# Output projections finished tile by tile, values projected first, first heads loaded inside the projection stage

### What does this kernel compute?

```python
x = x + cross_attention(layernorm(x), ctx)          # ends in: ctx_out @ Wo + bo
x = x + self_attention(layernorm(x))                # below; ends in: out @ wo
x = x + experts(layernorm(x))

def self_attention(x):                              # H = 32, HK = 8, HD = 32
    q = (x @ wq).reshape(Bb, Ll, H, HD).transpose(0, 2, 1, 3)
    k = jnp.repeat((x @ wk).reshape(Bb, Ll, HK, HD), n_rep, axis=2).transpose(0, 2, 1, 3)
    v = jnp.repeat((x @ wv).reshape(Bb, Ll, HK, HD), n_rep, axis=2).transpose(0, 2, 1, 3)
    scores = jnp.einsum('bhqd,bhkd->bhqk', q, k) / jnp.float32(np.sqrt(HD))
    attn = jax.nn.softmax(scores + amask[None, None, :, :], axis=-1)
    return jnp.einsum('bhqk,bhkd->bqhd', attn, v).reshape(Bb, Ll, Dm) @ wo
```

### Which lines change?

`project_and_norm`: the products of the first four weight row blocks keep their order; those of the last four go token tile by token tile, so that one tile's two banks end before the next tile's. VectorE adds, takes the statistics of and normalises a tile as soon as it ends. The transposes go tile by tile into the tile's own two banks, tiles 0 and 1 after the products of tiles 2 and 3; VectorE splits the transposed tile m - 1 after it has normalised tile m. The splits of weights and of the cross attention's result are issued row block by row block, one of weights and two of the result in turn. `project_qkv`: the values are split, multiplied and stored first, then the two key blocks, then the queries. The buffers and loads of a head group are made ahead of it (`heads_of_a_group`), and the first two groups are loaded at its end, each behind one of the last two stores. The mask is still built in `self_attention`.

```diff
...
                         act.wait_ge(multiplied, k - W + 1)
                     nc.scalar.activation(w_hi[:, k % W, :], w_raw[k], ACT.Copy).then_inc(hi_ready, 1)
 
-                for k in range(W):
+                for k in range(DK):
                     w_high(k)
-                for k in range(DK):
-                    if combine:
-                        nc.scalar.activation(keep["a_hi"][:, k, :], sums[:, k, :], ACT.Copy).then_inc(a_hi_ready, 1)
-                    if W <= k + 2 < DK:
-                        w_high(k + 2)
-                for k in range(DK):
-                    act.wait_ge(turned, k + 1)
-                    nc.scalar.activation(xt_hi[:, k, :], bank[k][:], ACT.Copy).then_inc(t_hi_ready, 1)
+                    if combine and k < W:
+                        for a in (2 * k, 2 * k + 1):
+                            nc.scalar.activation(keep["a_hi"][:, a, :], sums[:, a, :], ACT.Copy).then_inc(a_hi_ready, 1)
+                for n in range(2 * TM):
+                    m, h = divmod(n, 2)
+                    act.wait_ge(turned, n + 1)
+                    nc.scalar.activation(xt_hi[:, 4 * h:4 * h + 4, m * P:(m + 1) * P], bank[n][:, :].rearrange("p (k t) -> p k t", t=P), ACT.Copy).then_inc(t_hi_ready, 1)
 
             @block.vector
             def _(dve):
                     dve.wait_ge(a_hi_ready, k + 1)
                     nc.vector.tensor_tensor(keep["a_lo"][:, k, :], sums[:, k, :], keep["a_hi"][:, k, :].bitcast(F32), ALU.subtract).then_inc(a_lo_ready, 1)
 
-                for k in range(W):
+                def normalise(m):
+                    dve.wait_ge(rstd_ready, m + 1)
+                    nc.vector.tensor_scalar(xn[:, m, :], x[:, m, :], means[:, m, 0:1], rstd[:, m:m + 1], ALU.subtract, ALU.mult).then_inc(xn_ready, 1)
+
+                def turned_low(m):
+                    for h in range(2):
+                        n = 2 * m + h
+                        dve.wait_ge(t_hi_ready, n + 1)
+                        part = (slice(None), slice(4 * h, 4 * h + 4), slice(m * P, (m + 1) * P))
+                        nc.vector.tensor_tensor(xt_lo[part], bank[n][:, :].rearrange("p (k t) -> p k t", t=P), xt_hi[part].bitcast(F32), ALU.subtract).then_inc(t_lo_ready, 1)
+
+                for k in range(DK):
                     w_low(k)
-                for k in range(DK):
-                    if combine:
-                        a_low(k)
-                    if W <= k + 2 < DK:
-                        w_low(k + 2)
+                    if combine and k < W:
+                        a_low(2 * k)
+                        a_low(2 * k + 1)
+                    if bias is not None and k == W - 1:
+                        dve.wait_ge(in_bias, 32)
+                        for m in range(TM):
+                            nc.vector.tensor_tensor(x[:, m, :], x[:, m, :], bias_row[:], ALU.add).then_inc(biased, 1)
                 if bias is not None:
-                    dve.wait_ge(in_bias, 32)
-                if bias is not None:
-                    for m in range(TM):
-                        nc.vector.tensor_tensor(x[:, m, :], x[:, m, :], bias_row[:], ALU.add).then_inc(biased, 1)
                     dve.wait_ge(biased, TM)
                 for m in range(TM):
                     for h in range(2):
                     nc.vector.bn_aggr(means[:, m, :], stats[:, m, :, :]).then_inc(mean_ready, 1)
                     dve.wait_ge(mean_ready, m + 1)
                     nc.vector.tensor_scalar(var[:, m:m + 1], means[:, m, 1:2], 1e-5, None, ALU.add).then_inc(var_ready, 1)
-                for m in range(TM):
-                    dve.wait_ge(rstd_ready, m + 1)
-                    nc.vector.tensor_scalar(xn[:, m, :], x[:, m, :], means[:, m, 0:1], rstd[:, m:m + 1], ALU.subtract, ALU.mult).then_inc(xn_ready, 1)
-                for k in range(DK):
-                    dve.wait_ge(t_hi_ready, k + 1)
-                    nc.vector.tensor_tensor(xt_lo[:, k, :], bank[k][:], xt_hi[:, k, :].bitcast(F32), ALU.subtract).then_inc(t_lo_ready, 1)
+                    normalise(m)
+                    if m >= 1:
+                        turned_low(m - 1)
+                turned_low(TM - 1)
 
             @block.tensor
             def _(pe):
-                for k in range(DK):
+                def product(k, n):
+                    m, h = divmod(n, 2)
+                    for a, (s, w) in enumerate([("a_hi", w_hi), ("a_hi", w_lo), ("a_lo", w_hi)]):
+                        last = nc.tensor.matmul(bank[n][:], keep[s][:, k, m * P:(m + 1) * P], w[:, k % W, h * 512:(h + 1) * 512],
+                                                start=(k == 0 and a == 0), stop=(k == DK - 1 and a == 2))
+                    return last
+
+                def turn(m):
+                    pe.wait_ge(x_ready, 2 * m + 2)
+                    pe.wait_ge(xn_ready, m + 1)
+                    for h in range(2):
+                        for a in range(4):
+                            last = nc.tensor.transpose(bank[2 * m + h][:, a * P:(a + 1) * P], xn[:, m, (4 * h + a) * P:(4 * h + a + 1) * P], keep["identity"][:])
+                        last.then_inc(turned, 1)
+
+                for k in range(W):
                     pe.wait_ge(lo_ready, k + 1)
                     if combine:
                         pe.wait_ge(a_lo_ready, k + 1)
                     for n in range(2 * TM):
-                        m, h = divmod(n, 2)
-                        for a, (s, w) in enumerate([("a_hi", w_hi), ("a_hi", w_lo), ("a_lo", w_hi)]):
-                            last = nc.tensor.matmul(bank[n][:], keep[s][:, k, m * P:(m + 1) * P], w[:, k % W, h * 512:(h + 1) * 512],
-                                                    start=(k == 0 and a == 0), stop=(k == DK - 1 and a == 2))
-                        if k == DK - 1:
-                            last.then_inc(banked, 1)
-                    if k < DK - 1:
-                        last.then_inc(multiplied, 1)
-
-                pe.wait_ge(x_ready, 2 * TM)
-                pe.wait_ge(xn_ready, TM)
-                for k in range(DK):
-                    for m in range(TM):
-                        last = nc.tensor.transpose(bank[k][:, m * P:(m + 1) * P], xn[:, m, k * P:(k + 1) * P], keep["identity"][:])
-                    last.then_inc(turned, 1)
+                        last = product(k, n)
+                    last.then_inc(multiplied, 1)
+                for m in range(TM):
+                    for k in range(W, DK):
+                        if m == 0:
+                            pe.wait_ge(lo_ready, k + 1)
+                            if combine:
+                                pe.wait_ge(a_lo_ready, k + 1)
+                        for h in range(2):
+                            last = product(k, 2 * m + h)
+                            if k == DK - 1:
+                                last.then_inc(banked, 1)
+                    if m >= 2:
+                        turn(m - 2)
+                turn(TM - 2)
+                turn(TM - 1)
...
+def heads_of_a_group(nc, keep, ctx):
...
+    keep["load_qk"], keep["load_v"] = load_qk, load_v
...
-        v_out = sb("v_out", [P, TM, SKV * SD])
+        v_out = keep["sums"][:, 0:2, :].rearrange("p k (m n) -> p (k m) n", n=SKV * SD)
...
-                with sp.Fori(0, BLOCKS // 2 - 1) as i:
+                def load_w(i, b):
+                    sp.wait_ge(hi_ready, 2 * i + b + 1)
+                    sp.wait_ge(lo_ready, 2 * i + b + 1)
+                    sp.dma_start(w_raw[:, b, :, :], io["wqk"][bass.ds(2 * i + b, 1), :, :, :].rearrange("o p k n -> p (o k) n")).then_inc(in_w[b], 16)
+
+                for b in range(2):
+                    load_w(0, b)
+                    store(sp, b, QB + b, b + 1)
+                sp.wait_ge(v_taken, TM)
+                sp.dma_start(keep["v_dram"].rearrange("m p n -> p m n"), v_out).then_inc(v_stored, 16)
+                with sp.Fori(1, BLOCKS // 2 - 1) as i:
                     for b in range(2):
-
-                        sp.wait_ge(hi_ready, 2 * i + b + 1)
-                        sp.wait_ge(lo_ready, 2 * i + b + 1)
-                        sp.dma_start(w_raw[:, b, :, :], io["wqk"][bass.ds(2 * i + b + 2, 1), :, :, :].rearrange("o p k n -> p (o k) n")).then_inc(in_w[b], 16)
-                        store(sp, b, 2 * i + b, 2 * i + b + 1)
+                        load_w(i, b)
+                        store(sp, b, 2 * i + b - 2, 2 * i + b + 1)
+                sp.wait_ge(v_stored, 16)
                 for b in range(2):
-                    store(sp, b, BLOCKS - 2 + b, BLOCKS - 1 + b)
-                sp.wait_ge(v_taken, TM)
-                sp.dma_start(keep["v_dram"].rearrange("m p n -> p m n"), v_out[:]).then_inc(v_stored, 16)
+                    sp.wait_ge(stored[b], 32 * 3)
+                for b in range(2):
+                    store(sp, b, QB - 2 + b, BLOCKS - 1 + b)
+                    keep["load_qk"](sp, b, b)
+                    keep["load_v"](sp, b, b)
                 for b in range(2):
```

(66 more changed lines are left out.)

### What did one profiled run look like?

How to read it: one execution, slowest core, us unless ns; L and a number is a source line. 1 busy time by engine, 2 the same in 40 slices (tenths; PEclk the granted TensorE clock), 3 DMA queues, 4 the chain that set the end, 5 groups by cost and what they waited for, 6 DMA issues and landing times. The chain is left out here.

```text
span 2753.3 us, 35590 instructions
## 1 busy us (share of the span) xinstructions
PE 2532.0 (92%) x13416; PEld 1745.3 (63%) x13416; DVE 1590.3 (58%) x1590; ACT 1465.2 (53%) x2181; POOL 276.6 (10%) x189
## 2 busy tenths in 40 slices
PE   6799999999999799999999999977788789999993
PEld 4678777777777344444444444456665578888882
DVE  6643332323322467677676776755375548888884
ACT  2422222222222687877877888732374227877781
POOL 3011321213131100000000000000000020000002
PEclk9899999999999899999999999989898899999996
DMA  5434545454544545653333333312631167877414
GB/s 223 141 123 136 162 151 162 150 157 153 165 149 138 202 143 198 191 176 123 115 117 120 114 121 115 96 69 86 180 81 44 47 257 285 343 294 272 161 62 176
DMA packets 194746, 426.74 MB, mean 155 GB/s; under 512 B 19264, under 2 KB 95712, under 8 KB 192032
## 3 DMA queue, kind: packets, MB, share of 16 engines
q1 hardware_dynamic: 180464, 374.50, 41.3%
q0 software_dynamic: 14128, 50.12, 4.8%
HBM read 341.20 MB, written 154.14 MB: 180 GB/s over the span
## 5 line engine op out<-in xcount | busy, mean ns | idle before, releaser
L1022 ACT ACTIVATE a_e<-a_score,guard,rstd_all 128x512 f32<-128x512 f32 x1024 | 713.4, 777 | 199.3 <-PE a_score L1107 199.3
L1121 PE MATMUL a_acc<-a_e,a_v_in 128*64 128x512 f32 x2048 | 495.3, 604 | 0.0
L1107 PE MATMUL a_score<-a_q,a_k_in 64*128 64x512 f32 x3072 | 427.0, 410 | 16.2 <-DMA a_k_in<-k_scratch 16.2
L1107 PEld LDWEIGHTS a_score<-a_q,a_k_in 64*128 64x128 f32 x3072 | 270.1, 185 | 270.2 <-ACT a_e L1022 206.1
L721 ACT ACTIVATE sums<-c_kp,bias_k 128x512 fp32r<-128x512 f32 x128 | 88.2, 689 | 533.0 <-PE c_kp L873 533.0
L1042 DVE TENSOR_TENSOR x_now<-x_now,a_e 128x2048 f32<-128x2048 f32 x120 | 274.6, 2290 | 122.3 <-ACT a_e L1022 122.2
L1042 DVE TENSOR_TENSOR a_e_more<-a_e_more,a_e 128x2048 f32<-128x2048 f32 x120 | 274.4, 2289 | 115.1 <-ACT a_e L1022 115.0
L784 DVE SCALAR_TENSOR_TENSOR sums<-c_kp,bias_k,sums 128x512 fp32r<-128x512 f32 x128 | 96.1, 751 | 404.1 <-ACT x_now L724 403.8
L1121 PEld LDWEIGHTS a_acc<-a_e,a_v_in 128*64 128x64 f32 x2048 | 124.8, 136 | 239.6 <-issue 166.0
L697 POOL TENSOR_TENSOR rstd_all<-c_var,c_power 128x64 f32<-128x64 f32 x16 | 168.8, 10549 | 616.5 <-DVE c_var L807 616.5
L873 PE MATMUL c_kp<-c_c_hi,c_wk_hi 128*128 128x512 f32 x512 | 204.2, 399 | 10.9 <-DVE c_c_lo L777 7.9
(11 more groups left out here) (358 smaller groups left out, 4110.2 us busy)
## 6 DMA issues: line engine op xcount, KB each, us to landing
k_scratch<-sums SPq DMA_DIRECT2D x128, 512.0 KB, 2.6
a_k_in<-k_scratch SPq DMA_DIRECT2D x128, 512.0 KB, 3.6
q_t<-in_gate_up_dram SPq DMA_DIRECT2D x64, 768.0 KB, 5.2
w_raw_next<-in_gate_up_dram SPq DMA_DIRECT2D x64, 768.0 KB
w_raw_next<-in_down_dram SPq DMA_DIRECT2D x96, 512.0 KB
vc_scratch<-w_raw_next SPq DMA_DIRECT2D x64, 512.0 KB, 4.2
a_v_in<-vc_scratch SPq DMA_DIRECT2D x128, 256.0 KB, 2.7
c_raw<-in_ctx_t_dram SPq DMA_DIRECT2D x16, 1024.0 KB
```

The source lines that it names most:

```text
L1022: nc.scalar.activation(e[:, b, j, i, :], score[j][t % BANKS][:], ACT.Exp, bias=keep["guard"][:, 2 * p + j, masked:masked + 1], scale=keep[ ...
L1107: last = nc.tensor.matmul(score[j][t % BANKS][:], k_in[rows, b, kh, i * P:(i + 1) * P], q[rows, p % 2, part, :], start=(a == 0), stop=(a = ...
L1121: last = nc.tensor.matmul(acc[p % 2][rows, :], v_in[:, b, i, rows], e[:, g % 2, j, i, :], start=(chunk == 0 and i == 0), stop=(chunk == ST ...
```

### What were the times without the change?

| before | us |
|---|---|
| time, median of 3 runs | 2751.13 |
| profiled execution, span | 2755.04, 2753.3 |
| TensorE busy, share of the span | 92% |
| last product of cross attention ends, first product of `xo_` begins | 1810.0, 1822.60 |
| `xo_`: products end, transposes begin | 1869.2, 1880.02 |
| `xo_`: one tile's two adds and statistics on VectorE, start to start | 3.07 |
| `xo_`: last split of `xt_lo` ends, first product of `project_qkv` begins | 1887.26, 1889.93 |
| `project_qkv`: ScalarE's `v_hi` runs | 1889.47 to 1891.36 |
| `project_qkv`: its first matmuls begin 0.43 apart, from about 1893.7 on 0.227 apart | |
| `project_qkv`: last low part of a query/key block ends, value products run | 1947.59, 1946.07 to 1957.74 |
| first scores of self attention begin | 1970.16 |
| `so_`: first add begins, last split of `xt_lo` ends | 2154.55, 2177.30 |

### What was predicted before the run?

TensorE was taken as busy 92% of the span, with the change acting in the stretches where it is not. 3.5 + 6.6 + 6.6 - 2.0 + 3.8 = 18.5 us less gave 2733 us, range 2725 to 2742.

### Did it help?

Run time went down by 0.52%.

The changed kernel took 2737.89 us (median of four runs, 2733.57 to 2740.93) against 2752.05 for the kernel before on the same chip (also four runs): a ratio of 0.9948, with a 95% interval of 0.9931 to 0.9965. Timed once more, beside the projections alone, it took 2732.13 us (five runs, 2731.25 to 2733.99) against 2751.67, a ratio of 0.9931 (0.9917 to 0.9944). The profile shown first is of the first timing, with a span of 2739.2 us; its execution took 2740.93 us, the longest of the four.

A forecast was written before the change was run, and what follows sets the result against it.

The forecast's parts named there:

- Start of the first projection: Start of `xo_`: one low part of weights instead of four ahead of the sums' low part; about 3.5 of 12.6 us go.
- The tail of each projection: Ends of `xo_` and `so_`: only the tail of tiles 2 and 3 stays; each ends about 6.6 us earlier.
- About 2 us lost at the start of the next stage: Start of `project_qkv`: the value split precedes the first product in place of one weight block's; about 2 us lost.
- The gap ahead of the first scores: End of `project_qkv`: the 12.4 us key load wait goes, a chain of about 8.6 us replaces it; 3.8 us gained.
- The way to slower: Both projections: TensorE stays slow through the second half, costing 39 us, ending about 2772 us; slower given 0.03.

### Why was the prediction right, and where a term was mis-sized?

The forecast was 18.5 us less, 2733 us. The kernel took 2737.9 us in the timing of the forecast, 14.2 less than the kernel before, and 2732.1 us when it was timed again, 19.5 less. **The gain comes from the two output projections**: with the new projections alone, and everything else as before, the kernel took 2732.9 and 2733.3 us in two timings, 18 to 19 us less than before, which is all that the whole change brings. The two parts of the new projections, the order of the splits and the work tile by tile, were not run apart; their shares are read from the stages. With the query/key/value part and the early loads alone it took 2753.2 us against 2751.8, a ratio of 1.0005 (0.9996 to 1.0015), which is nothing.

That the sum comes within 1 us of the second timing is in part luck. Its terms gave 16.7 us to the projections (3.5, 6.6 and 6.6) and 1.8 to the other half (3.8 gained, 2.0 lost). The projections alone gave 18.9 and 18.4, and the other half alone nothing that could be measured: one miss makes up for the other.

- *Start of the first projection, 3.5 us, since one weight split instead of four stands ahead of the first product.* Right: TensorE's idle time there went from 12.60 to 9.20 us in all profiles with the new order.
- *The tail of each projection 6.6 us shorter.* Right, mechanism and size. From first product to last split, the first projection took 64.66 us before and 57.95 after, 6.7 less; TensorE's granted clock stood at 0.50 for the first 5.9 and 6.1 us of it. The second took 64.75 and 57.12, 7.6 less, with 6.2 and 4.3 us at 0.50; 1.9 us less at half the pace are worth about 0.9, by estimate, which leaves 6.7 here too. The order of work is the one followed through: VectorE makes the low part of transposed tile 1 ahead of tile 3's statistics, and the tail from the end of tile 2's products to the last split took 16.9 us. Up to 1.5 us more came off the first in other profiles, where TensorE's clock rose earlier at the start of the stage (after 2.8 us in that of the second timing).
- *About 2 us lost at the start of the next stage, where the larger value split comes first.* Right: 2.67 us became 4.59.
- *The gap ahead of the first scores 3.8 us shorter, from 12.4 to 8.6.* This is the mis-sized term. It read 11.56 us in the profile of the first timing, 10.28 in that of the second. The sum counted the issues behind the last product, the engines' meeting and the mask, and has no term for the landing of the last store, which the stage waits for before it ends. It would need none if the store landed 2.3 us after its issue, as before. It is issued behind the loads of the first head group, though, and landed after 7.9 and 6.7 us, so the stage waited for it once all was issued, for 3.0 and 1.8 us. With the second group's loads moved away from behind it, the store still took 6.7 us; with the wait for it taken out of the stage's end, the gap read 8.46 us, as forecast.
- *Not in the sum: the run of products of the query/key/value stage.* It grew from 67.81 to 69.07 us, but the order of the values accounts for a part only: with the projections alone, this stage as before, it read 68.85 and 68.89, and in the whole change's second timing 68.25. Most of these differences are the length of the slow pace at the stage's start: the clock stands at 0.50 for 3.5 us before, 5.1 and 3.3 in the two timings of the change, 5.6 and 5.7 with the projections alone. What the new order adds is one wait of TensorE, 0.3 to 1.1 us in the profiles with the values first, for a block of weights. The store of the values is now issued right ahead of that block's load, and ScalarE's longest wait for a block, 0.8 us before, read 2.60. That the store delays the load was read from the trace and not run alone, and one profile of the projections alone, without such a store, has a wait of 2.1.
- *The way to slower, TensorE held at the slow pace through the second half of both projections.* It did not happen: TensorE waits for nothing between the tiles' products, and its one wait of 5.3 us comes after the last.

The value split and the longer run of products take back what the shorter gap gives (in the profile with this half alone 1.9 and 1.7 us against 2.8), so the second half of the change nets nothing that these runs can measure. For the distance from the forecast in the first timing, 4.9 us, no cause in the change was found beside the late store (3.0 us in that profile): the profile of that timing shows self attention, whose products are the same, 2.9 us longer than before, with two group sums at the low clock instead of one (1.8 to 2.2 us each), and the kernel's second timing, whose profile has one, ended 0.9 us below the forecast. What decides how many of these sums fall into a slow stretch stays open, as does the spread of 1805 to 1810 us at which the unchanged part up to the end of cross attention ends, and why the unchanged experts take 1.2 to 3.4 us less in the profiles with the new projections. The last may be a part of what the projections gave beyond their forecast.

### What carries over to other kernels?

Where all output tiles end together and a chain on another engine follows, let the last part of the contraction go tile by tile; the chain then runs beside the products, and what remains is the chain of the last tile plus whatever the other engine's order puts ahead of it. A load issued early on a queue delays the stores issued behind it: if a stage ends with a wait for such a store, the early load is paid for at that wait. Move the wait to the first reader of the data, which brought the gap here to 8.46 us, or issue the stores first, which was not run.

### What did the runs show of the hardware?

A store of 256 KB that lands 2.3 us after its issue with no load ahead of it took 6.7 us behind nine loads of a head group (about 1.4 MB), with nothing issued after it. The DMA engines were busy at a share of 0.97 for 5.6 of these 6.7 us. After a gap of 9.2 us, TensorE's granted clock stood at 0.50 for 6.1 us in one execution and rose to 1.00 after about 3 us in another, with the same code and the same length of gap; and within self attention the same group sum ran at 1.00 in one group and at 0.72 or 0.55 on average in another. Such stretches, 1.5 to 2.2 us of time each, are as large as the smaller terms of a sum like this one, and one profile does not tell them from an effect of the change.
